# Moving the preparations of a graph layer to other places in the engine programs

### What is the reference?

```python
edge_index = stack([src, dst])                      # 50,000 edges, 3,125 nodes, width 256
xn  = layernorm(x)
# message branch: msg = silu([xn[src], xn[dst], w] @ mW1 + mb1); msg = layernorm(msg)
#   msg = silu(msg @ mW2 + mb2); agg = segment_sum(msg, src)
#   gnn = xn + silu([xn, agg] @ uW1 + ub1) @ uW2 + ub2
# mixing branch (8 heads of 64): q, k, v = xn @ Wqkv.T; k and v are normalised by head
#   dots = k.T @ v;  mix = (q @ dots / n) @ Wout.T + bout
x = x + gnn(xn, edge_index, w) + mix(xn)
x = x + expert_ffn(layernorm(x))                    # 8 experts, the best 2 of each token
```

### Which lines change?

Nothing is computed otherwise; instructions move. GpSimd makes the constant of the counting matmuls first, and TensorE waits for that one alone. Of the three turned weight tiles one stays ahead of the place matmuls, and two (with their ScalarE copies) go behind them. The layer norm statistics move from behind the router arithmetic: eight blocks ahead of the last landing, seventeen and the aggregation ahead of the wait for the router matmuls. The centring of the key and value weights moves from behind the table loop into it, after blocks 6 and 9. The records are turned ahead of mixP in four banks of their own, the last load behind the diagonal. The clearing of the sums moves behind the signal of the diagonal, and the load of uW1 waits for the mixG matmuls where it waited for their copies.

```diff
         SORT_IN = 2 + PIECES
+        RECS = [7, 4, 5, 6]
         N_DST = [(NB + 1) // 2, NB // 2]
...
             load_table()
-            sp.wait_ge(mixG_sb, KD)
+            sp.wait_ge(mixG_ps, KD)
             sp.dma_start(uw1_sb[:], uW1.rearrange("(k p) n -> p k n", p=128)).then_inc(uw1_in, 16)
...
             st = Steps(pool, pool_step)
+            st.did(pool.memset(pick_h[:], 0.0))
+            st.join()
+            pool.affine_select(out=pick_h[:], in_=pick_h[:], compare_op=ALU.not_equal, fill=1.0, base=1 - NB,
+                               pattern=[[1, 2 * NB - 1]], channel_multiplier=0).then_inc(sort_consts, 1)
             st.did(pool.iota(iota[:], [[1, 256]], channel_multiplier=0, allow_small_or_imprecise_dtypes=True))
...
             st.did(one_h)
-            st.did(pool.memset(pick_h[:], 0.0))
             st.did(pool.iota(pairs_f[:], [[1, 128], [0, 2]], channel_multiplier=0,
...
                                       pattern=[[1, 128]], channel_multiplier=-1))
-            pool.affine_select(out=pick_h[:], in_=pick_h[:], compare_op=ALU.not_equal, fill=1.0, base=1 - NB,
-                               pattern=[[1, 2 * NB - 1]], channel_multiplier=0).then_inc(sort_consts, 1)
             st.did(pool.affine_select(out=backward[:], in_=ident[0:32, 0:32], compare_op=ALU.not_equal, fill=-1.0, base=-1,
...
-            pe.wait_ge(sort_consts, N_SORT)
+            pe.wait_ge(sort_consts, 1)
             for b in range(NB):
...
                       start=True, stop=True).then_inc(prep_ps, 1)
-            pe.wait_ge(wmix_in, 48)
-            for c in range(KD):
+            def turn_kv(c):
                 for q in range(2 * QC):
...
                 m.then_inc(wT_ps, 1)
-            for j in range(QC):
-                for o in range(KD):
-                    m = turn(bank(j // 2, 128, first=j % 2 * D + o * 128), wout_nat[:, o, j * 128:j * 128 + 128], 128)
-            m.then_inc(wT_ps, 1)
+            pe.wait_ge(wmix_in, 48)
+            turn_kv(0)
+            pe.wait_ge(sort_consts, N_SORT)
             pe.wait_ge(from_in, 32)
-            pe.wait_ge(wT_sb, KD + 1)
             for b in range(NB):
...
             pe.wait_ge(placed, NB)
+            for c in range(1, KD):
+                turn_kv(c)
+            for j in range(QC):
+                for o in range(KD):
+                    m = turn(bank(j // 2, 128, first=j % 2 * D + o * 128), wout_nat[:, o, j * 128:j * 128 + 128], 128)
+            m.then_inc(wT_ps, 1)
             pe.wait_ge(prep_ok, BOUNDS_OK)
+            pe.wait_ge(wT_sb, KD + 1)
             for g in range(GROUPS):
...
+            def turn_records(g):
+                for v in range(FIELDS):
+                    m = turn(bank(RECS[g], LT, first=v * LT),
+                             table_in[0:LT, g].rearrange("p (e f) -> p f e", f=FIELDS)[:, v, :], LT)
+                m.then_inc(table_ps, 1)
+            pe.wait_ge(recs_in, 16)
+            pe.wait_ge(kn_ok, NB)
+            for g in range(LOADS - 1):
+                turn_records(g)
             pe.wait_ge(diag_ok, 1)
+            turn_records(LOADS - 1)
             for j in range(QC):
...
-            pe.wait_ge(recs_in, 16)
-            for g in range(LOADS):
-                if g >= 2:
-                    pe.wait_ge(w_lo_ok, g - 1)
-                for v in range(FIELDS):
-                    m = turn(bank(6 + g % 2, LT, first=v * LT),
-                             table_in[0:LT, g].rearrange("p (e f) -> p f e", f=FIELDS)[:, v, :], LT)
-                m.then_inc(table_ps, 1)
...
             A(wkvT[:, 0, :], ps[:, 4:6, :].rearrange("p a n -> p (a n)"), ACT.Copy).then_inc(wT_sb, 1)
-            act.wait_ge(wT_ps, 2)
-            A(wkvT[:, 1, :], ps[:, 2:4, :].rearrange("p a n -> p (a n)"), ACT.Copy).then_inc(wT_sb, 1)
-            act.wait_ge(wT_ps, 3)
-            A(woutT[:].rearrange("p j n -> p (j n)"), ps[:, 0:2, :].rearrange("p a n -> p (a n)"), ACT.Copy)\
-                .then_inc(wT_sb, 1)
             act.wait_ge(sort_consts, N_SORT)
...
             reach(0)
+            act.wait_ge(wT_ps, 2)
+            A(wkvT[:, 1, :], ps[:, 2:4, :].rearrange("p a n -> p (a n)"), ACT.Copy).then_inc(wT_sb, 1)
+            act.wait_ge(wT_ps, 3)
+            A(woutT[:].rearrange("p j n -> p (j n)"), ps[:, 0:2, :].rearrange("p a n -> p (a n)"), ACT.Copy)\
+                .then_inc(wT_sb, 1)
             for g in range(GROUPS):
...
                 A(kv_ss[0:NP, :], kv_ss[0:NP, :], ACT.Sqrt, bias=eps_col[0:NP, :], scale=1.0 / HD).then_inc(kvsd_ok, 1)
+            act.wait_ge(scattered, 16 * GROUPS * RUNS)
+            for g in range(LOADS):
+                act.wait_ge(table_ps, g + 1)
+                A(recs[:, g * LT:g * LT + LT, 0:2].rearrange("p t f -> p f t"),
+                  bank(RECS[g], 2 * LT).rearrange("p (f t) -> p f t", f=2), ACT.Copy)
+                w_hi = recs[:, g * LT:g * LT + LT, 2].bitcast(F32R)
+                A(w_hi, bank(RECS[g], LT, first=2 * LT), ACT.Copy).then_inc(table_sb, 1)
             act.wait_ge(mixP_ps, 1)
...
                 A(mixG[:, c, :], bank(2 + c, D), ACT.Copy, scale=1.0 / N).then_inc(mixG_sb, 1)
-            act.wait_ge(scattered, 16 * GROUPS * RUNS)
-            for g in range(LOADS):
-                act.wait_ge(table_ps, g + 1)
-                A(recs[:, g * LT:g * LT + LT, 0:2].rearrange("p t f -> p f t"),
-                  bank(6 + g % 2, 2 * LT).rearrange("p (f t) -> p f t", f=2), ACT.Copy)
-                w_hi = recs[:, g * LT:g * LT + LT, 2].bitcast(F32R)
-                A(w_hi, bank(6 + g % 2, LT, first=2 * LT), ACT.Copy).then_inc(table_sb, 1)
             act.wait_ge(small_in, 16 * SMALL)
...
                     land(g - 1)
+            dve.wait_ge(x_in, 16)
+            FIRST = 8
+            for t in range(FIRST):
+                st.did(dve.bn_stats(stats[R, t, :], res[R, t, :]))
             land(GROUPS - 1)
...
             dve.memset(nw_t[:], 0.0).then_inc(wrg_ok, 1)
+            for t in range(FIRST, NB):
+                st.did(dve.bn_stats(stats[R, t, :], res[R, t, :]))
+            st.join()
+            for t in range(NB):
+                st.did(dve.bn_aggr(meanvar[R, t, :], stats[R, t, :]))
+            st.join()
+            dve.tensor_copy(nw_t[R, 0, 0:1], meanvar[R, 0, 0:1]).then_inc(var_ok, 1)
             dve.wait_ge(router_ps, 1)
...
-            dve.wait_ge(x_in, 16)
-            def block_stats(t):
-                step(dve.bn_stats(stats[R, t, :], res[R, t, :]))
-                st.did(dve.bn_aggr(meanvar[R, t, :], stats[R, t, :]))
-            for t in range(NB):
-                st.did(dve.bn_stats(stats[R, t, :], res[R, t, :]))
-            st.join()
-            for t in range(NB):
-                st.did(dve.bn_aggr(meanvar[R, t, :], stats[R, t, :]))
-            st.join()
-            dve.tensor_copy(nw_t[R, 0, 0:1], meanvar[R, 0, 0:1]).then_inc(var_ok, 1)
             dve.wait_ge(sd_ok, 1)
...
                                   ALU.subtract, ALU.mult).then_inc(xn_ok, 1)
+            heads = wkvT[:].rearrange("p k (h d) -> p (k h) d", d=HD)
             for t in range(NB):
...
-            dve.wait_ge(wT_sb, KD + 1)
-            heads = wkvT[:].rearrange("p k (h d) -> p (k h) d", d=HD)
-            step(dve.tensor_reduce(wmean[:], heads, AX.X, ALU.add))
-            step(dve.tensor_scalar(wmean[:], wmean[:], 1.0 / HD, None, ALU.mult))
-            dve.tensor_tensor(heads, heads, wmean[:].unsqueeze(2).broadcast_to([128, KD * 2 * HEADS, HD]),
-                              ALU.subtract).then_inc(wkv_centered, 1)
+                if t == 6:
+                    dve.wait_ge(wT_sb, KD + 1)
+                    step(dve.tensor_reduce(wmean[:], heads, AX.X, ALU.add))
+                    step(dve.tensor_scalar(wmean[:], wmean[:], 1.0 / HD, None, ALU.mult))
+                if t == 9:
+                    dve.tensor_tensor(heads, heads, wmean[:].unsqueeze(2).broadcast_to([128, KD * 2 * HEADS, HD]),
+                                      ALU.subtract).then_inc(wkv_centered, 1)
...
             st.join()
-            dve.memset(agg[:], 0.0).then_inc(diag_ok, 1)
+            dve.memset(nw_t[:], 0.0).then_inc(diag_ok, 1)
             dve.wait_ge(diag_ok, 1)
+            st.did(dve.memset(agg[:], 0.0))
             for g in range(LOADS):
...
                 T = slice(g * LT, g * LT + LT)
-                dve.tensor_tensor(recs[:, T, 3].bitcast(F32R), bank(6 + g % 2, LT, first=2 * LT), recs[:, T, 2], ALU.subtract)\
+                dve.tensor_tensor(recs[:, T, 3].bitcast(F32R), bank(RECS[g], LT, first=2 * LT), recs[:, T, 2], ALU.subtract)\
                    .then_inc(w_lo_ok, 1)
...
                 dve.wait_ge(mixed_ps, t + 1)
```

### Where does the old version spend its time?

The page is one execution under the profiler, slowest core; times in us unless marked ns, Lnnn a source line. Parts: engine busy times, 40 slices in busy tenths (PEclk is TensorE's granted clock), DMA queues, the critical chain, the costliest instruction groups (busy, mean ns, idle before and its releaser), DMA issues.

```text
span 1641.4 us, 34880 instructions
## 1 busy us (share of the span) xinstructions
PE 1437.0 (88%) x8790; PEld 1187.2 (72%) x8791; DVE 1186.9 (72%) x4459; ACT 981.2 (60%) x2146; POOL 840.4 (51%) x1203
## 2 busy tenths in 40 slices
PE   5564999988899999999999999999999855999991
PEld 2453664545599999999999999999997644777771
DVE  6998436662589899999989999898994367444442
ACT  2241223432388888888888888888884352665661
POOL 1387750004166666666666666666650002666651
PEclk7565799998799999999999999999999987999996
DMA  7400120002022222222222222222734052344437
GB/s 192 86 4 5 37 53 15 1 0 62 21 74 74 73 71 76 70 74 72 71 74 74 70 74 74 70 74 73 71 58 154 1 202 102 66 65 70 67 58 250
DMA packets 63011, 118.03 MB, mean 72 GB/s; under 512 B 21730, under 2 KB 41474, under 8 KB 62451
## 3 DMA queue, kind: packets, MB, share of 16 engines
q0 software_dynamic: 36560, 77.33, 20.6%
q1 hardware_dynamic: 25616, 36.80, 7.2%
q10 hardware_dynamic: 780, 3.24, 0.5%
HBM read 92.57 MB, written 24.72 MB: 71 GB/s over the span
## 4 chain that ended last, share of the span: by engine, by line
PE 75%; DVE 14%; ACT 4%; issue 4%; DMA 2%; POOL 0%; DVEq 0%; ACTq 0%; POOLq 0%
PE ps L929 12%; PE ps L690 9%; PE ps L1021 6%; PE ps L909 5%; PE ps L818 5%; PE ps L899 5%; PE ps L896 4%; PE ps L891 4%; PE ps L892 4%; PE ps L782 3%; DVE place_val_t L1384 3%; PE ps L919 2%; DVE lane_hot_e_t L1379 2%; PE ps L1048 2%; PE ps L1047 2%
## 5 line engine op out<-in xcount | busy, mean ns | idle before, releaser
L638 POOL DMA_INDIRECT msg_t<-dst_table,stage_idx x448 | 447.7, 999 | 105.9 <-issue 43.0
L929 PE MATMUL ps<-msg_t,hot_t 128*125 128x256 f32 x896 | 241.4, 392 | 14.8 <-issue 7.6
L1152 ACT ACTIVATE msg1n_t<-msg_t,nw_b,nw_y 128x256 f32<-128x256 f32 x448 | 243.7, 598 | 0.0
L1169 ACT ACTIVATE msg_t<-msg_t 128x512 f32<-128x512 f32 x224 | 141.5, 632 | 102.5 <-DVE msg_t L1563 102.5
L891 PE MATMUL ps<-w_hi_t,msg1T_hi_t 128*128 128x256 f32 x672 | 198.4, 310 | 0.0
L604 POOL DMA_INDIRECT sorted_edges<-sort_sb_t,chunk_to x112 | 135.0, 1205 | 87.8 <-DVE chunk_to L1371 54.3
L892 PE MATMUL ps<-w_lo_t,msg1T_hi_t 128*128 128x256 f32 x672 | 179.8, 282 | 0.0
L929 PEld LDWEIGHTS ps<-msg_t,hot_t 128*125 128x125 f32 x896 | 151.1, 188 | 33.0 <-ACT msg_t L1159 10.0
L909 PE MATMUL ps<-src_hi_t,hotT_t 127*128 x448 | 160.6, 378 | 3.7 <-ACT hotT_t L1165 3.7
L1563 DVE TENSOR_TENSOR msg_t<-ps,msg_t 128x512 f32<-128x512 f32 x224 | 152.6, 681 | 3.0 <-PE ps L909 3.0
L896 PE MATMUL ps<-w_hi_t,msg1T_lo_t 128*128 128x256 f32 x672 | 153.5, 282 | 0.0
(11 more groups left out here) (344 smaller groups left out, 3580.4 us busy)
## 6 DMA issues: line engine op xcount, KB each, us to landing
w_sb_t<-in_L_ffn_W_dram SPq DMA_DIRECT2D x16, 512.0 KB, 7.8
msg_t<-dst_table,stage_idx POOLq DMA_INDIRECT x448, 2.8
res_t<-in_x_dram SPq DMA_DIRECT2D x1, 3125.0 KB
total<-zero_chunks_t SPq DMA_DIRECT2D x1, 3125.0 KB, 38.4
dst_table<-dst_stage SPq DMA_DIRECT2D x25, 125.0 KB
xm_table<-xm_t POOLq DMA_DIRECT2D x5, 625.0 KB, 8.4
total<-res_t SPq DMA_DIRECT2D x1, 3125.0 KB
sum_b_t<-total ACTq DMA_DIRECT2D x5, 625.0 KB, 11.5
```

The costliest lines, as they stand in the source:

```text
L638: pool.indirect_dma_start(out=msg1[:, k, j, :], out_offset=None, in_=dst_table, in_offset=bass.IndirectOffsetOnAxis(stage_idx[:, half, q:q ...
L929: m = pe.matmul(bank(7, D, rows=NP), hot[:, (k - 8) % TURN, j, 0:NP].bitcast(F32), msg2[:, k % 2, j, :], start=(j == 0), stop=(j == G - 1))
L1152: m = A(msg1n[:, (k + 1) % 2, j, :], msg1[:, kk, j, :], ACT.Identity, bias=nw_b[:, kk, j:j + 1], scale=nw_y[:, kk, j:j + 1])
L1169: A(v, v, ACT.Silu).then_inc(msg1_sb, 1)
```

### How fast was the old version?

| what | value |
|---|---|
| time, median of 3 runs | 1641.29 us (1638.68 to 1643.94) |
| profiled execution, its own time | 1643.16 us |
| its span | 1641.4 us |
| mean granted TensorE clock | 0.923 |
| busy share: TensorE, VectorE, ScalarE, GpSimd | 88%, 72%, 60%, 51% |
| chain that ended last: TensorE, VectorE, ScalarE | 75%, 14%, 4% |
| VectorE writes the one-hot blocks | from 7.61 us, 4.95 us for 25 |
| turns of two loads of records on TensorE | 0.82 us |

### Did it help?

The kernel now needs 1.6% less time.

The kernel takes 1614.56 us (median of four runs, 1614.31 to 1615.71) against 1640.88 us (four runs, 1638.68 to 1643.94): a ratio of 0.9841, 95% interval 0.9826 to 0.9856. That is 26.3 us less, where 23.2 us were forecast. The profiled execution after took 1614.69 us, with a span of 1612.9 us and a mean granted TensorE clock of 0.933.

The account below looks back on a forecast made before the run. The first 390 us were taken as a chain of waits through one engine at a time, the edge loop behind as TensorE-bound and untouched. 1.5 + 2.0 + 8.4 + 4.8 + 1.5 + 5.0 = 23.2 us, so 1618 us; range 1611 to 1626 us.

Parts of the forecast that it names:

- Statistics: VectorE's idle stretches around the last landing, router matmuls and square root: moved statistics and router arithmetic fill them, 8.4 us together.
- Centring and the key and value matmuls behind it: After the table loop: TensorE's 5.71 us wait hidden but for 0.9 us, 4.8 us; first sixteen matmuls faster, 1.5 us.
- Clearing: Between diagonal and mixP: 5.39 us of clearing go behind it, the last record turn (0.4 us) comes in, 5.0 us gained.
- may start slower: Update stage: TensorE idles ahead of it and may start slower, set against uW1's load leaving 0.4 us earlier.
- Start: Kernel's beginning: counting matmuls about 1.5 us sooner, and about 2 us less VectorE idling for the place matmuls.
- the place step: At the start: VectorE's 2.19 us wait for place matmuls mostly goes with one ScalarE copy ahead, say 2 us.
- the early constant: At the start: with their own constant made first, the 25 counting matmuls start about 1.5 us sooner.
- The way named for a slower end: Edge loop, roughly 1,080 us: a clock granted 2.5% lower costs 27 us, giving 1645 us; chance of slower 0.02.

### Why was the prediction right, and where its terms were off?

The main cause of the 26.3 us is that the waits on TensorE's path in the first 390 us got shorter: preparations moved into idle time, and the clearing moved off the path. With the statistics alone put back the kernel took 9.6 us more, with the centring 7.2 us, with the clearing 11.9 us, and with the two parts at the start together 1.3 us. These sum to 30.0 us, 3.7 us over the whole gain. Not all of that belongs to the parts: in the profiles with the statistics and with the clearing put back the table loop, whose length changed from profile to profile (third point below), took 2.4 and 2.6 us more than in the one after. What the rest is stays open, and the turning of the records alone was not tried.

- **Statistics: 8.4 us were forecast, and it was right.** The three idle stretches of VectorE (2.74, 3.93 and 1.72 us) shrank to 0.28 us, and the first turn of normalised rows came 8.4 us sooner relative to the first sorted group. With the statistics put back TensorE's gap ahead of it went from 6.44 to 15.05 us. Adding up the idle time that movable work can fill, with the rows beside it, gave the right size.
- **Centring and the key and value matmuls behind it: 4.8 + 1.5 us forecast, 4.5 + 1.7 us in the traces.** Right in mechanism and size: with the centring put back the gap was 5.71 us again, and the first sixteen matmuls took 8.99 us against 7.10 us.
- **The table loop: not forecast, 2.6 us in the two traces, and not to be booked to the change.** The granted clock came up to full earlier in the loop in the profile after. Among the six profiles in which TensorE waits the same 6.4 us ahead of the loop, three show 73.3 to 73.5 us and three 76.1 us; the two with a wait of 15 us (before, and with the statistics put back) show 76.1 and 75.9 us. One pair of profiles would have booked this to the change. Whether the shorter wait makes the short kind more frequent is not shown. The Trainium skill (TensorE: Matmul & The Clock Gate, "What's actually happening") says that the number of slow matmuls at a start varies between runs of one kernel; these profiles, of kernels that run the same loop, agree, with 2.6 to 2.9 us between the two kinds.
- **Clearing: 5.0 us forecast; this was the term most mis-sized.** The way from the last dots to mixP got 6.2 us shorter, as 1.40 us of idle time ahead of the clearing moved along with its 5.39 us. The step that failed was to count the wait alone: with the shorter gap mixP and mixG ran at a granted clock of 1.00 in place of 0.56, which is another 4.2 us. In five further profiles with the clearing moved that stretch took 6.72 to 7.63 us against 10.93 us, so the clock is worth 3.3 to 4.2 us there. With the clearing alone put back TensorE waited 6.74 us, the clock fell to 0.59, and the kernel took 11.9 us more; by the stages of its profile 9.4 us are the clearing's and 2.6 us a long table loop.
- **The update stage "may start slower", set against 0.4 us for the earlier load of uW1: too cheap.** The records no longer fill that wait, TensorE idles 4.04 us, and the first 24 matmuls took 9.53 us against 7.04 us, so 2.5 us were given back (1.5 to 2.7 us in five further profiles with that wait, at 8.57 to 9.69 us). Extra turns that keep TensorE busy there brought them to 6.89 us and the kernel to 1611.00 us.
- **Start: 3.5 us forecast, 1.6 us in the traces, 1.3 us when taken back.** The wait of 2.19 us of the place step went, as forecast. The step that failed is the early constant, 1.5 us: GpSimd's program shifted with it, and two VectorE steps that had taken 0.52 and 0.37 us took 1.36 and 1.24 us beside GpSimd's iotas, so that the one-hot blocks came from 8.81 us on and not from 7.61 us. The forecast took their old start for fixed. With the early constant alone put back the first sorted group started at 49.51 us, 1.97 us sooner than before the change: the 2.0 us forecast for the place step held, and the constant's 1.5 us were not there.

So the sum was near because terms missed in both directions: too little for the clearing (8.4 us net with what the update stage gave back, against 5.0 us), too much for the start. That these misses partly cancelled is luck. The way named for a slower end, a lower clock in the edge loop, did not occur: from its first matmul to the first turn of the sums it took 824.4 us before and 823.7 us after. The forecast priced that way over a loop of roughly 1,080 us, which is too long: 2.5% of 824 us would cost 21 us and give 1639 us, not 1645 us.

### What carries over to other kernels?

Add up the idle stretches on the path that movable work can fill, and check in each that the moved work's inputs are there; here that sized the statistics within 0.2 us. Then ask of every gap that you shorten or lengthen at what granted clock the matmuls behind it run: here the clock added 4.2 us in one place and took 2.5 us in another. Before booking a stretch of matmuls that start after a gap to a change, look at it in a second profile with the same code.

### What did the runs show of the hardware?

- Two VectorE steps on SBUF operands were held while GpSimd wrote an iota. A TENSOR_SCALAR of 125x400 took 0.37 us alone and 1.24 us beside an iota of 0.87 us, ending 0.23 us after it, in all five profiles with that order of GpSimd's program. A CAST of 125x400 ended 0.23 to 0.24 us after an iota of 1.51 us in all eight profiles, whether it had started at 4.38 or at 5.32 us, and so took between 0.52 and 1.36 us. The Trainium skill (SBUF — State Buffer, "Who interferes with whom") says that such steps in a two-port mode and GpSimd exclude each other, and that the one issued first goes first. The traces agree that VectorE's step waits; but the TENSOR_SCALAR that was held is shown 0.14 us ahead of the iota's start, and no run shows which mode it was in.
- TensorE fell to half its clock after short gaps, but not each time: after 2.97 to 2.98 us of idling the eight last dots took 2.07 to 2.08 us in seven of the eight profiles, where they take 1.06 us in the loop (granted clock 0.50 in the profiles before and after), and 1.16 us in the eighth, with the statistics put back. So the length of the gap alone does not settle it. After 1.18 us of idling the first sixteen key and value matmuls kept the full clock (7.10 us) in all six profiles with that gap.
- A memset of 128x6400 floats on VectorE took 5.39 us with 1.40 us of idle time ahead of it in both places where it stood, 6.79 us together; what the 1.40 us are stays open.
